# Padding the masks and biases of three tree networks, turning the second attention's output product around, moving softmax sums and one convolution tap, with new instruction orders

## The diff under test

- Masks: `Sel48` holds full 128x128 blocks, with rows 48 to 127 zero, and one product per 128 hidden units takes the place of two. `nsel`, `selT` and the biases `FB2` also get 128 rows.
- Output product of X: the values of a head (120x32, half of it zeros) are the weights, and 128 columns of probabilities stream; two heads add up in one 32-column tile. The result is already transposed, so the transposes go, and ACT copies two halves. The probabilities are divided before, by POOL.
- Softmax sums: `accum_out` on the exponentials of A (text keys) and X.
- The first convolution tap is computed by ACT instead of DVE.
- Memory: the residual has 6 buffers in turn (`NR`), so `x[6]` and `x[7]` are loaded later; staging has 3 slots; some tiles are shared.
- `SETUP` is unchanged in content; all five order lists and `BANKS` are new.

```diff
-SLOTS = 4
+SLOTS = 3
+NR = 6
...
-        FB2 = low[0:48].rearrange("r (j n) -> r j n", j=3)
+        FB2 = low[:].rearrange("r (j n) -> r j n", j=3)
...
-        Sel48 = sb("Sel48", [48, 3, MF, 2], bf16)
+        Sel48 = sb("Sel48", [P, 3, MF, P], bf16)
...
-        R = sb("R", [P, NB, NT, D])
+        Rs = sb("Rs", [P, NR, NT, D])
+
+        def R(b):
+            return Rs[:, b % NR]
...
+            for n, piece in enumerate((low[32:64], low[64:128, DI:], Sel48[:], selT[:], nsel[:])):
+                nc.gpsimd.memset(piece, 0.0).then_inc(padded, 1)
+                po.wait_ge(padded, n + 1)
...
             def pool_X(b):
...
+                for t in range(NT):
+                    p = Pr[HALVES.index(("X", b, t)) % 2]
+                    for h in range(2):
+                        po.wait_ge(den2_ready, b * NT + t + 1)
+                        nc.gpsimd.tensor_tensor(p[:, 8 * h:8 * h + 8], p[:, 8 * h:8 * h + 8],
+                                                rden2[:, t, 8 * h:8 * h + 8].unsqueeze(2).broadcast_to([P, 8, KEYS]),
+                                                ALU.mult).then_inc(probs2_ready, 1)
+                        yield f"norm{t}{h}"
...
-                            last = nc.scalar.activation(p[:, h, 0:TEXT], s4[:, i, 0:TEXT], ACT.Exp, bias=nmx[:, t, h:h + 1])
+                            last = nc.scalar.activation(p[:, h, 0:TEXT], s4[:, i, 0:TEXT], ACT.Exp, bias=nmx[:, t, h:h + 1],
+                                                        accum_out=den[:, t, 0, h:h + 1])
...
+                    for m in (2 * g, 2 * g + 1):
+                        last = nc.scalar.activation(xs[:, m], Uin[:, m, 0:T], ACT.Identity, bias=col("conv_b", m),
+                                                    scale=col("conv_w", KC * m))
+                    last.then_inc(tap_ready, 1)
...
-                            last = nc.scalar.activation(p[:, h], s4[:, i], ACT.Exp, bias=nmx2[:, t, h:h + 1])
+                            last = nc.scalar.activation(p[:, h], s4[:, i], ACT.Exp, bias=nmx2[:, t, h:h + 1],
+                                                        accum_out=den2[:, t, h:h + 1])
...
-                act.wait_ge(*filled("X", b, "oT"))
-                copy(o2T[:].rearrange("p k t -> p (k t)"), bank("X", b, "oT")).then_inc(free_of("X", b, "oT"), 1)
-                yield "oT"
+                    act.wait_ge(*filled("X", b, f"o{t}"))
+                    copy(o2T[:, :, t * P:(t + 1) * P], bank("X", b, f"o{t}")[:, 0:ND * P].rearrange("p (k t) -> p k t", t=P))\
+                        .then_inc(free_of("X", b, f"o{t}"), 1)
+                    yield f"o{t}"
...
-                    vec.tensor_reduce(den[:, t, 0], p[:, :, 0:TEXT], AX.X, ALU.add)
...
-                    for m in ms:
-                        last = vec.tensor_scalar(xs[:, m], Uin[:, m, 0:T], col("conv_w", KC * m), col("conv_b", m),
-                                                 ALU.mult, ALU.add)
-                    link(last)
...
-                    o = bank("X", b, f"o{t}")[:, 0:H1 * (DH1 + 1)].rearrange("p (h d) -> p h d", d=DH1 + 1)
-                    link(vec.reciprocal(rd2[:, t], o[:, :, DH1]))
-                    vec.tensor_tensor(o2[:, t], o[:, :, 0:DH1], rd2[:, t].unsqueeze(2).broadcast_to([P, H1, DH1]), ALU.mult)\
-                        .then_inc(free_of("X", b, f"o{t}"), 1)
-                    yield f"o{t}"
+                    dve.wait_ge(*emptied("X", b, f"T{t}3"))
+                    vec.reciprocal(rden2[:, t], den2[:, t]).then_inc(den2_ready, 1)
+                    yield f"den{t}"
...
-                        pe.wait_ge(*emptied("X", b, f"T{t}{g}"))
+                        pe.wait_ge(probs2_ready, 4 * b + 2 * t + g // 2 + 1)
...
-                        for h in range(8 * f, 8 * f + 8):
-                            last = mm(bank("X", b, f"o{t}")[:, h * (DH1 + 1):(h + 1) * (DH1 + 1)], PT[:, h], V2[:, h],
-                                      start=True, stop=True)
+                        for a in range(2):
+                            for i in range(4):
+                                h = 8 * f + 2 * i + a
+                                last = mm(bank("X", b, f"o{t}")[32 * i:32 * i + 32, f * P:(f + 1) * P], V2[:, h], PT[:, h],
+                                          start=a == 0, stop=a == 1)
...
-                            for a in range(2):
-                                last = mm(h[LW * a:LW * (a + 1)], Sel48[:, j, m, a:a + 1].broadcast_to([48, LW]), nsel[:],
-                                          start=False, stop=True)
+                            last = mm(h, Sel48[:, j, m], nsel[:], start=False, stop=True)
```

More of the change, by code:

```diff
@@ L82 @@
     "X": [("x4T",), ("q2",)] + [(f"T{t}{g}", f"T{t}{g + 1}") for t in range(NT) for g in (0, 2)]
-         + four("QT0") + [("o0",), ()] + four("QT1") + [("o1",), (), ("oT",), ("y3",)],
+         + four("QT0") + [("o0",), ()] + four("QT1") + [("o1",), (), ("y3",)],
     "F": [("x5T",), ("node",), ("selT",)]
@@ L94 @@
+    X7 F5 F6:2 X7 F6:5 F7:7
 """
 POOL_ORDER = """
[L96 to L99, removed]
@@ L100 @@
-    S7:14 E7 X7 F6 X7 F7
+    Z A0:7 A1:2 B0 Z D0 S0:4 A1:2 S0 A1:2 S0:7 A1 S0:6 A2 S0:2 B1 S0:6 A2 S0:6 D1 E0 X0 A2:4 S1:6 A2 A3 S1 X0 S1 X0:3
+    S1:3 A3 S1 B2 S1:4 X0 A3:2 S1:2 A3:2 S1:4 A3 A4 S1:2 A4 S1:4 B3 S1:4 D2 S2:2 E1 A4 X1 A4:3 S2:8 A4 S2:2 X1:4 A5
+    S2:6 A5 S2 X1 S2:13 D3 A5:2 E2 B4 X2 F0 A5:2 S3:16 A5 X2:4 S3:2 A6 S3:2 A6 S3 X2 S3:11 D4 E3 X3 B5 A6:2 F1 A6:2
+    S4:8 A6 X3:2 A7 X3 S4:2 X3 S4:4 X3 S4:8 A7 S4:4 F2 S4:6 A7 D5 A7 E4 A7:2 X4 S5:6 B6 S5:6 X4:2 A7 X4:2 S5:6 X4 S5:8
+    F3 S5:2 B7 S5:4 D6 S6:2 E5 X5 S6:12 X5:2 S6 X5:2 S6:5 X5 F4 S6:12 D7 S7:2 E6 X6 S7:10 X6:4 F5 S7:4 X6 S7:16 E7
@@ L101 @@
+    X7:3 F6 X7:3 F7
 """
 ACT_ORDER = """
[L103 to L106, removed]
@@ new lines @@
+    N3 S2 F0 A4:2 X1 A4 N3:2 X1 A4:4 S2 X1:2 A4:6 S2:2 F0 A4 X1:2 A4 N3 S2 X1:2 F0 B4 X1:2 B4 S2 X1:2 F0 X1:2 F0 N3 F0
+    X1:3 S2 D3:2 X1:2 D3 X1 S2:2 F0 A5 S2 F0 A5:4 S2 A5 F0:2 S2 F0 A5:5 S2 F0 A5 B4 F0 S3 F0 S3 A5:3 S3 A5:4 F1 X2 A5
+    X2 A5 N4:2 F1 A5:2 X2 S3 A5:2 X2 S3 F1:2 S3 F1:2 A5 S3 X2 S3 X2 F1:2 S3 X2 F1:2 A5 S3 F1 X2 S3 X2:2 B5 S3 F1 X2:3
+    B5 X2 F1 X2:5 F1 X2 S3 F1 A6 S3 N4 A6:2 F1 A6 S3 A6 N4 S3 A6 F1 A6 B5 A6 N4 A6 D4:2 A6 D4 F1 A6:2 S4:2 X3 F1 A6 X3
+    A6:5 F2 A6:2 N5 X3:2 A6:3 F2 A6:2 S4 N5 S4 X3:2 A6 F2 A6 F2 S4 F2 X3:2 F2 S4:2 X3:2 B6 F2 X3 S4 X3:3 B6 F2 X3:3 F2
@@ new lines @@
+    X3:2 S4 X3 F2:2 S4:2 F2:3 S4 F2:2 S4 N5 S4 F2 A7 S4 A7 F2 A7:2 F2 S4 A7:4 N5 F3 A7:3 N5 F3 D5:3 F3:2 A7 F3:2 A7:4
+    S5:2 X4 A7:3 F3 S5 B6 X4 S5 A7 X4:2 S5 A7 S5 A7:3 X4:2 A7:2 S5 X4:2 F3:2 S5 F3 A7 X4:3 F3 X4:3 S5 N6 X4:5 S5 F3 X4
+    S5 F3 S5 F3:3 B7 N6 S5 B7 F3 S5 F3 B7 F3 N6 S5 F4 S5 N6:2 F4 D6:2 N7 D6 F4:2 S6 F4 S6 F4 S6 N7:2 S6 F4:4 X5 F4 X5
+    S6 N7 X5:2 S6:2 X5:2 F4:2 S6 F4 X5:2 F4:2 S6 X5:4 S6 X5:2 F4 S6 X5 F4 X5:4 N7 F4 X5 S6 D7 S6 D7:2 F5:2 S6 F5 S6
+    F5:3 S6 F5 S7 F5:2 S7 F5:2 S7:2 F5:2 X6 F5 S7 X6 F5:2 S7 X6:2 S7 X6:2 F5:2 X6:2 F5 X6:2 S7 X6:4 S7 X6:5 S7 X6 S7
@@ L118 @@
+    F6 S7 F6:2 S7 F6:2 S7 F6 S7:2 F6:9 X7 F6 X7:3 F6 X7:2 F6 X7 F6 X7:13 F7:19
 """
 DVE_ORDER = """
[L120 to L123, removed]
@@ L134 @@
-    F6 X7:2 F6 X7 F6 X7 F7:5
+    Z A0 Z A0 Z:8 A0:4 Z:3 A0:5 Z:2 A0 Z:5 A0:2 B0:3 Z A1 B0:4 A1 Z:5 B0 Z B0 Z N0:3 A1:6 D0 S0:6 A1 S0:2 A1:2 S0:3 A1
+    S0:9 A1 S0:2 A1 S0:2 B1 S0 B1 S0 B1 S0 B1:3 S0 B1 S0:2 A2 S0:3 B1 S0:2 B1 S0:3 N1 S0:2 N1 S0 A2 N1 S0:5 D1 S0 A2
+    S0 A2:3 E0 A2:2 S1:2 E0 A2 E0 A2:2 S1:2 A2 S1:3 X0:2 S1:4 X0:2 S1:2 A2 X0:2 A2 A3 S1 X0 B2 X0:2 S1 B2 X0 S1 B2:5
+    A3 S1:5 B2 S1:2 B2 S1:2 A3:2 S1 A3:2 S1:2 X0 A3 X0 A3:4 S1:3 A3 N2 S1 N2 S1:4 N2 A3 S1 A3 A4 S1 B3 S1 F0 B3 A4 B3
@@ new lines @@
+    S1 B3:4 S1:2 F0 S1:4 D2 B3 A4:2 B3 A4:2 S1:2 S2 A4:2 S2 E1 S2:3 E1 A4:2 E1 A4 S2:2 A4 S2 X1:2 S2:6 N3 X1:2 S2 N3
+    S2:3 A4 X1:2 A4 S2:2 X1:3 S2 B4 S2 X1 B4 A5 S2:2 N3 S2:7 A5 S2 X1 S2:2 X1 S2:2 A5 S2:2 A5 S2 A5 S2:2 A5 S2 A5 S2:2
+    A5 S2:2 D3 S2 B4 F0 S2 B4:4 A5 E2 S3 A5 S3 A5 S3 E2 S3 B4 E2 F0 B4 A5 F0 F1 X2:2 S3:2 F1 S3:9 X2 S3:3 X2 S3:3 X2
+    S3:3 X2 S3:4 A5 X2:2 A5 X2 S3 A6 X2 S3:2 B5:2 S3 A6 S3:3 X2 S3:2 N4 X2 S3 N4 S3:3 A6:2 S3:6 A6:2 B5 S3 B5:3 A6 E3
+    A6 B5 F1 N4 E3 D4 E3 B5 A6:3 F1 B5 A6 F1 X3 S4 X3 F2 S4:2 F2 S4:2 X3:2 S4:6 X3:2 S4:3 A6 X3:2 A6 X3 S4 A7 S4 X3 S4
@@ new lines @@
+    B6 S4:2 B6 S4:5 X3 S4 X3 S4:9 A7 S4:5 F2 S4:2 N5 F2 A7:2 S4 A7 S4 F2 N5 S4 A7 S4 A7 F3 S4:2 F3 A7 S4 A7:3 E4 N5 E4
+    D5 A7 E4 S5:6 B6 S5 B6:4 X4:2 S5:5 B6 X4:2 B6 S5:2 X4:2 S5:6 X4:3 S5:2 A7 X4 A7 S5:7 X4 S5 X4 S5:4 N6 B7 S5 B7 S5
+    F3 S5:3 B7 S5:2 B7:4 F3 N6 S5 F3 S5:2 B7 F4 S5 B7 F4 N6 S5:2 D6 S5 S6:2 E5 S6:3 E5 S6 N7 E5 N7 S6:4 X5:2 S6:6 X5:2
+    S6:5 X5:2 S6:4 X5:3 S6 X5 S6:2 F4 S6:3 N7 S6 X5 F4 X5 S6 F4 S6 F5 S6 F5 S6:11 D7 S6:2 S7:2 E6 S7:3 E6 S7 E6 S7:5
+    X6:2 S7:3 X6:2 S7:3 F5 X6:2 S7:3 X6:3 F5 X6 S7:3 F5 S7:4 X6 S7 X6 S7:2 F6 S7 F6 S7:17 E7:3 X7:4 F6 X7:5 F6:2 X7:3
@@ L135 @@
+    F7:5
 """
 PE_ORDER = """
[L137 to L140, removed]
@@ L151 @@
```

(95 more changed lines are left out.)

142 lines of the change are left out of this document (49 added, 93 removed).

## The program it belongs to

```python
def reference(x, ctx, ...):                  # x (8, 256, 256), ctx (8, 120, 192)
    x = norm(x + causal_filter(x, filt))                       # stage A
    x = norm(x + cross_attention_16x64(x, ctx))                # A: 116 text keys, 4 more with a softmax of their own
    x = norm(x + top2_of_8_experts(x))                         # stage B
    x = norm(x + x + selective_scan_block(rmsnorm(x)))         # N (4 conv taps), D, S (16 states), E
    x = norm(x + cross_attention_16x16(x, ctx))                # stage X, 120 keys
    q, k, v = (tree(x, net) for net in nets)                   # stage F: three trees of 16 leaves
    x = norm(x + softmax(q @ k.T / 16) @ v)

def tree(x, net):
    sel = one_hot(leaf reached by 4 sign decisions)            # (tokens, 16)
    hidden = relu(x @ w1[l] + b1[l]) * sel[:, l]               # 16 leaves x 64 wide
    return sum over l of hidden @ w2[l] + sel @ b2
```

## Where the time went without the edit

| | before |
|---|---|
| time, median of 3 | 1503.95 us |
| profiled execution: time / span | 1502.97 / 1501.0 us |
| PE busy | 1357.8 us (90%), 7056 matmul records |
| PEld (weight loads) busy | 1014.0 us (68%) |
| DVE busy | 1102.5 us (73%) |
| ACT busy | 753.1 us (50%) |
| POOL busy | 479.8 us (32%) |
| mean granted TensorE clock | 0.908 |
| chain that ended last | PE 73%, DVE 13%, issue 9%, ACT 2% |

### Profiler output for the unedited kernel

One profiled execution on the slowest core, in us unless ns is written; L12 is line 12 of the kernel. 1 busy time (PEld: TensorE's weight loads), 2 busy tenths in 40 slices (PEclk: granted clock), 3 DMA queues, 4 the chain that ended last, 5 costly groups with the idle time before them and its releaser, 6 DMA issues.

```text
span 1501.0 us, 19741 instructions
## 1 busy us (share of the span) xinstructions
PE 1357.8 (90%) x7056; PEld 1014.0 (68%) x7056; DVE 1102.5 (73%) x1711; ACT 753.1 (50%) x1845; POOL 479.8 (32%) x370
## 2 busy tenths in 40 slices
...
GB/s 247 132 110 90 88 115 42 14 49 35 28 32 17 61 66 60 18 127 63 60 26 57 95 82 46 57 31 94 60 84 57 8 118 58 70 57 56 64 85 35
DMA packets 72137, 101.09 MB, mean 67 GB/s; under 512 B 16298, under 2 KB 58322, under 8 KB 72042
## 3 DMA queue, kind: packets, MB, share of 16 engines
...
## 4 chain that ended last, share of the span: by engine, by line
PE 73%; DVE 13%; issue 9%; ACT 2%; DMA 1%; SPq 0%; POOL 0%; DVEq 0%; POOLq 0%; ACTq 0%
PE ps L1562 11%; PE ps L1575 6%; PE ps L1406 4%; PE ps L1508 4%; PE ps L1295 4%; PE ps L1380 3%; PE ps L1577 3%; PE ps L1424 3%; PE ps L1564 3%; PE ps L1323 2%; PE ps L1314 2%; PE ps L1490 2%; PE ps L1267 2%; DVE hs L1099 2%; PE ps L1500 2%
## 5 line engine op out<-in xcount | busy, mean ns | idle before, releaser
L583 POOL TENSOR_TENSOR acc<-acc,hs 128x512 f32<-128x512 f32 x256 | 334.9, 1330 | 482.3 <-DVE hs L1099 478.0
L1099 DVE TENSOR_TENSOR_SCAN hs<-dA,hs 128x1024 f32<-128x1024 f32 x128 | 300.8, 2350 | 0.9 <-ACT dA L781 0.7
L781 ACT ACTIVATE dA<-dt,Aneg 128x255 f32<-128x255 f32 x512 | 217.3, 503 | 76.1 <-DVE hs L1099 72.5
L1562 PE MATMUL ps<-x5T,FW 128*128 128x256 f32 x768 | 218.4, 408 | 6.7 <-issue 5.7
L1091 DVE TENSOR_TENSOR hs<-dtx,ps 128x1024 f32<-128x1024 f32 x128 | 154.2, 1205 | 15.1 <-PE ps L1454 13.7
L1562 PEld LDWEIGHTS ps<-x5T,FW 128*128 128x128 f32 x768 | 133.6, 193 | 44.4 <-issue 17.6
L1106 DVE TENSOR_TENSOR hs<-hs,ps 128x1024 f32<-128x1024 f32 x128 | 155.8, 1217 | 2.7
L524 POOL TENSOR_TENSOR rstd<-var,half 128x2 f32<-128x2 f32 (+1 forms) x48 | 47.3, 985 | 308.1 <-DVE var L884 307.7
L837 ACT ACTIVATE hid<-ps,Cols 128x256 f32<-128x256 f32 x192 | 80.5, 478 | 120.3 <-PE ps L1564 119.9
L1575 PE MATMUL ps<-hid,FW 128*128 128x256 f32 x512 | 117.1, 382 | 4.3 <-issue 4.3
L1575 PEld LDWEIGHTS ps<-hid,FW 128*128 128x128 f32 x512 | 95.2, 190 | 19.6 <-issue 7.6
...
## 6 DMA issues: line engine op xcount, KB each, us to landing
...
```

The lines of the kernel that those rows point to most:

```text
L583: nc.gpsimd.tensor_tensor(a2, a2, hs[:, (NS * b + n) % 3, 2 * h:2 * h + 2], ALU.add).then_inc(added, 1)
L781: last = nc.scalar.activation(dA[:, n % 2, m, 1:T], d[:, m, 1:T], ACT.Exp, scale=Aneg[:, m, n:n + 1])
L1099: vec.tensor_tensor_scan(h1, dA[:, n % 2].rearrange("p m t -> p (m t)"), h1, 0.0, ALU.mult, ALU.add)\
L1562: mm(h, FW1[:, k, m * P:(m + 1) * P], x5T[:, k], start=k == 0, stop=False)
```

## Measured

New time over old: 0.9403, so faster.

The change takes the median from 1503.75 us to 1414.05 us (four runs, 1410.97 to 1415.57): a ratio of 0.9403, with a 95% interval of 0.9382 to 0.9424. The profiled execution took 1410.97 us with a span of 1408.9 us; the mean granted TensorE clock was 0.929, against 0.908 before.

A forecast was written before the change was run, and what follows sets the result against it. TensorE was taken as the bound: masks 39 us, outputs 32, transposes about 6 and a few for biases made about 80 us, some 75 reaching the end, slightly more with VectorE's relief. Forecast 1425 us, range 1375 to 1472 us.

The forecast's parts named there:

- TensorE sets the end: Whole kernel: TensorE, busy for 90% of the span with 73% of the chain of waits, decides when the kernel ends.
- The masks, 39 us in the sum: Mask products of the nets: two become one and the gap behind may close, 0.2 us for each of 192 groups.
- The biases, "a few us": Bias products of the nets: they may give a few us of TensorE's time.
- The output product, 32 us and 6 us for transposes: Second attention's outputs on TensorE: 32-column tiles take 32 us off 66.4, dropped transposes about 6 us more.
- VectorE, "a little more" from its relief: VectorE's lighter load adds a little to the some 75 us of TensorE's saving expected to reach the end.
- the 59 us that I took off VectorE: VectorE loses 33 us of sums, 16 us of taps and some 10 us of divisions, so doesn't become the limit.
- The strongest way to the other side: GpSimd's division before the transposes stops TensorE 7.4 us in each of 16 half-stages, 118 us: about 1540 us; slower had 0.07.

## Review

### Why the prediction came out right

The main cause of the gain is less work on TensorE, above all the zero rows. With the mask and bias products cut back to 48 rows and nothing else altered, the kernel took 1479.72 us and not 1414.05: the rows that hold only zeros are worth 65.7 us of the 89.7 gained. With them a group of four hidden products and its mask takes 0.97 us in place of 1.27.

- "TensorE sets the end": right. Undoing the masks and biases added 73.7 us to TensorE's busy time and 70.1 us to the kernel; turning the output product of the second attention back added 52.7 and 40.1 us; both together 133.0 and 123.7 us. I had expected four fifths to all of a saving to reach the end, and 76% to 95% did.
- The masks, 39 us in the sum: the place was right, the size and its split were wrong. I counted 0.1 us a group for having one product and not two, up to 0.2 us for the gap behind the masks, and took 0.2 us of these 0.3. Measured, one product of 48 rows in place of two of 64 columns gives 0.02 us a group (1.29 to 1.27 us), since the two had run side by side. The 128 rows give 0.30 us (1.27 to 0.97): at 48 rows neither the mask's weights nor those of the next product are loaded ahead, so time goes before the mask as well as behind it. The part before it didn't show in the 0.86 us that I read for four products without a gap, since that was a piece of the chain; from start to start these four took 0.96 us in the kernel before, behind work of 96 rows, against 1.06 us behind a mask (start, length, what):

```profile
713.98 1.03 PE L1562 MATMUL ps<-x5T,FW 128*128 128x256 f32 x4
714.94 0.30 PE L1564 MATMUL ps<-nsel,Sel 48*64 48x256 bf16 x2
715.17 1.13 PE L1562 MATMUL ps<-x5T,FW 128*128 128x256 f32 x4
716.23 0.29 PE L1564 MATMUL ps<-nsel,Sel 48*64 48x256 bf16 x2
```

  The term should have been about 60 us for 192 groups; with the biases the old form costs 70.1 us. And 24 of the 192 groups lie in the last 81 us, an eighth and not a twentieth.
- The biases, "a few us": a bias product takes 0.43 us in place of 0.63, which is 10 us for 48 of them. The mechanism is that of the masks.
- The output product, 32 us and 6 us for transposes: somewhat small. It fell from 66.4 to 19.6 us busy, by 46.8 us, and below the 34.8 us of the 64-column product that I took for it; turned back alone, without the transposes (6.4 us before), it costs 40.1 us.
- VectorE, "a little more" from its relief: too small. With the sums over the text keys and the first convolution tap put back on it, the kernel takes 23.5 us more, though ScalarE then gets lighter. Of the 59 us that I took off VectorE only 45.4 went, since the three taps that it kept grew from 42.3 to 53.2 us. But a relief of 45 us on the second-busiest engine was worth half its size here, with the busiest relieved.
- What the sum left out: something was given back at the start. TensorE is idle for 69.9 us of the first 350 us, against 38.1 before, and that is all of its added idle time (30.0 us in the whole span). With masks, biases and the output product in the old form, under the orders made for the new form, the rest of the change makes the kernel 35.2 us slower than before. In the trace TensorE waits at the start for a row of short things: 10.35 us for the copy that stands behind the stores of staged values, 6.7 us for VectorE's work on the first scan and 6.7 us for its norm, where the longest such wait before was 3.4 us in that stretch; the 11.2 us for GpSimd's division of the first attention are mostly old (9.3 us before). A fourth staging slot gave nothing (1413.88 us), so the number of slots isn't the reason. Which of the new orders, the divisions on GpSimd and the later loads of the last two sequences makes the start slower wasn't isolated and stays open.
- The strongest way to the other side, GpSimd's new division stopping TensorE for 118 us: it didn't. The transposes waited for it 6.4 us in all, although each division takes 1.96 us, and those of the first attention grew from 1.75 to 2.10 us.

So the time of 1425 us was near 1414 partly by luck: the masks with the biases and VectorE's relief were too small by some 31 and 20 us, and the 32 us of idle time at the start weren't in the sum. Undone one by one, the masks with the biases, the output product and VectorE's two pieces come to 133.7 us against 89.7 gained; such costs don't strictly add up (two of them together cost 13.5 us more than their sum), so the difference is only a rough measure of what was given back. The direction and the order of causes were read rightly; the errors in the terms leaned against each other.
